# A fused transformer block: earlier mask and copy of one tile, later row stores, a permuted state product, and a loop of four steps written out

### Which function is being tuned?

```python
x = L0_attn_x                                   # (8, 512, 256) float32
h = _layernorm(x) * (1 + ca) + sa
x = x + ga * attention(h)                       # 16 heads of 16
h = _layernorm(x) * (1 + cb) + sb
x = x + gb * ffn(h)                             # 8 experts, top 2, capacity 512

# attention, in chunks of 128 tokens, q and k through elu(.) + 1
scores = where(mask, einsum('bqd,bkd->bqk', qi, ki), 0)
num = einsum('bqk,bkd->bqd', scores, vi) + einsum('bqd,bde->bqe', qi, S)
kcum = cumsum(ki, axis=1) + z[:, None, :]
den = sum(qi * kcum, axis=-1, keepdims=True)
out = num / den
S2 = S + einsum('bkd,bke->bde', ki, vi)
```

### What was edited?

Five things: (1) the loop over pairs of steps is a Python loop, so its four steps are written out on all engines, and the batch numbers in them are constants in place of registers; (2) SyncE issues the row stores of a batch one step later, behind the transfers of `rden`; (3) ScalarE copies the lower part of tile 2 (`lower(attend, 2)`) before `exp_q(front, 0)`; (4) VectorE masks tile 2 before it normalises tile 0; (5) the state product has its columns in another order, and VectorE puts them back as it reads them. With constants, the small extra instruction that `hold` adds behind a wait on a register falls away in the four steps, too.

```diff
+def before(b):
+
+    if not b or isinstance(b.n, int) and b.n == 0:
+        return None
+    return batch(b.h - 1, 1) if b.p == 0 else batch(b.h, 0)
...
-    with eng.Fori(1, last - 1) as i:
+    for i in range(1, last - 1):
         step(batch(i + 1, 0), batch(i, 1), batch(i, 0), batch(i - 1, 1))
         step(batch(i + 1, 1), batch(i + 1, 0), batch(i, 1), batch(i, 0))
...
+                last_route = before(route)
...
                 if attend:
                     rden_to_dram(attend)
+                    rden_to_heads(attend)
                 if early:
                     load_x(early)
-                if attend:
-                    rden_to_heads(attend)
+                if last_route:
+                    rows_of(last_route)
...
-                if route:
-                    sp.wait_ge(S["row_on"], 2 * (route.n + 1))
-                    rows_h(route)
-                    rows_gate(route)
+
+            def rows_of(b):
+                sp.wait_ge(S["row_on"], 2 * (b.n + 1))
+                rows_h(b)
+                rows_gate(b)
...
             def tail(a, r):
+                rows_of(before(r))
                 load_mod(a)
...
                     exp_k(front, 1)
+                if attend:
+                    lower(attend, 2)
+                if front:
                     exp_q(front, 0)
...
                     front_kt(front, 0)
-                if attend:
-                    lower(attend, 2)
...
-                by_head = v_tok[b.p][:, t, :, :].rearrange("p s (d k r) -> p k r s d", k=KH, d=HD)
+                by_pair = v_tok[b.p][:, t, :, :].rearrange("p s (d k r) -> p k s d r", k=KH, d=HD)
                 for k in range(KH):
-                    last = mm(kv_bank[:, k * P:(k + 1) * P].rearrange("p (r s d) -> p r s d", s=2, d=HD),
-                              k_tok[b.p][:, t, k * P:(k + 1) * P], by_head[:, k, :, :, :],
+                    last = mm(kv_bank[:, k * P:(k + 1) * P].rearrange("p (s d r) -> p s d r", s=2, d=HD),
+                              k_tok[b.p][:, t, k * P:(k + 1) * P], by_pair[:, k, :, :, :],
...
-                v.tensor_tensor(state[t % 2][:, :, :],
-                                kv_bank[:, 0:KH * P].rearrange("p (k e) -> p k e", k=KH),
-                                same_head[:, :].unsqueeze(1).to_broadcast([P, KH, P]), ALU.mult)\
+                v.tensor_tensor(state[t % 2][:, :, :].rearrange("p k (r e) -> p k r e", r=GROUPS),
+                                kv_bank[:, 0:KH * P].rearrange("p (k e r) -> p k r e", k=KH, r=GROUPS),
+                                same_head[:, :].rearrange("p (r e) -> p r e", r=GROUPS).unsqueeze(1)
+                                .to_broadcast([P, KH, GROUPS, ROWS32]), ALU.mult)\
...
                     k_max(front, 0)
                 if attend:
+                    mask(attend, 2)
                     normalise(attend, 0)
...
                 if attend:
-                    mask(attend, 2)
                     residual(attend, 1)
```

### What does the profiler show before the change?

The page is one execution under the profiler, slowest core; times in us unless marked ns, Lnnn a source line. Parts: engine busy times, 40 slices in busy tenths (PEclk is TensorE's granted clock), DMA queues, the critical chain, the costliest instruction groups (busy, mean ns, idle before and its releaser), DMA issues.

```text
span 452.1 us, 11123 instructions
## 1 busy us (share of the span) xinstructions
PE 373.8 (83%) x4042; PEld 316.1 (70%) x4042; DVE 302.9 (67%) x880; ACT 224.4 (50%) x395; POOL 229.3 (51%) x295
## 2 busy tenths in 40 slices
PE   3695989989889798697987998998339999999980
PEld 0554868878668577586866876986329999888970
DVE  7572585879687485579759859777835666666640
ACT  1664456755645633475475575245406444444510
POOL 4224052654753542249258256066064888888664
PEclk9998899989979976899999999999758999999996
DMA  8204405406503530650362261167548788877544
GB/s 239 88 0 88 128 2 121 126 8 176 161 2 99 153 90 8 183 155 1 76 197 70 59 184 55 24 200 239 187 123 254 174 200 214 221 181 148 80 46 46
DMA packets 50285, 54.34 MB, mean 120 GB/s; under 512 B 6837, under 2 KB 42550, under 8 KB 50238
## 3 DMA queue, kind: packets, MB, share of 16 engines
q1 hardware_dynamic: 43070, 40.98, 31.6%
q0 software_dynamic: 7168, 12.72, 14.0%
HBM read 31.84 MB, written 17.65 MB: 109 GB/s over the span
## 4 chain that ended last, share of the span: by engine, by line
PE 42%; DMA 13%; DVE 13%; issue 11%; SPq 8%; ACT 6%; POOL 5%; POOLq 1%; DVEq 0%; ACTq 0%
PE bank L1108 5%; PE quad L1164 5%; DMA rden_rows<-rden_flat 4%; PE bank L1086 4%; PE bank L1222 4%; DMA xg<-token_rows,tok_i 3%; PE bank L1193 3%; SPq L443 3%; PE bank L1210 3%; SPq L475 3%; POOL out L724 3%; ACT k_bd L799 2%; DMA rden<-rden_rows 2%; PE quad L1438 2%; PE quad L1439 2%
## 5 line engine op out<-in xcount | busy, mean ns | idle before, releaser
L724 POOL DMA_INDIRECT out<-x,tok_i x32 | 52.4, 1636 | 17.0 <-issue 8.2
L1164 PE MATMUL quad<-qT,k_bd 32*128 32x128 f32 (+1 forms) x1024 | 41.5, 291 | 18.0 <-ACT sT L807 17.1
L1164 PEld LDWEIGHTS quad<-qT,k_bd 32*128 32x128 f32 x1024 | 36.5, 198 | 26.6 <-ACT sT L807 21.5
L713 POOL DMA_INDIRECT xg<-token_rows,tok_i x32 | 35.5, 1108 | 25.0 <-DVE tok_i L1970 13.4
L636 POOL TENSOR_TENSOR x<-x_sb,bo_g 128x256 f32<-128x256 f32 x32 | 22.3, 727 | 49.6 <-DVE in_slot L1819 29.2
L1682 DVE TENSOR_TENSOR sT<-quad,causal_sub 128x512 f32<-128x512 f32 x64 | 40.5, 673 | 5.1 <-PE quad L1164 5.1
L1222 PE MATMUL bank<-wog,oT 128*128 128x256 f32 x128 | 35.8, 404 | 8.2 <-DVE oT L1672 8.2
L807 ACT ACTIVATE sT<-quad 128x256 f32<-128x256 f32 x64 | 23.2, 384 | 37.5 <-DVE sT L1682 37.5
L620 POOL TENSOR_TENSOR kcum<-qT,kcum 128x512 f32<-128x512 f32 x16 | 21.0, 1321 | 38.7 <-DVE qT L1635 21.1
L1000 ACT ACTIVATE in_hi<-quad 128x512 fp32r<-128x512 f32 x32 | 19.1, 598 | 41.4 <-PE quad L1440 41.0
L1438 PE MATMUL bank<-w_hi,in_hi 128*128 128x256 f32 x128 | 37.1, 290 | 0.3 <-DVE in_lo L1986 0.3
(11 more groups left out here) (229 smaller groups left out, 1024.9 us busy)
## 6 DMA issues: line engine op xcount, KB each, us to landing
x_sb<-x SPq DMA_DIRECT2D x8, 512.0 KB, 4.6
v_bd<-v_tok SPq DMA_DIRECT2D x32, 128.0 KB, 2.6
out<-x SPq DMA_DIRECT2D x8, 512.0 KB, 4.3
token_rows<-mod_all SPq DMA_DIRECT2D x8, 512.0 KB, 5.5
w_sb<-w1T SPq DMA_DIRECT2D x8, 512.0 KB, 4.8
w_sb<-w2T SPq DMA_DIRECT2D x8, 512.0 KB, 5.1
token_rows<-h SPq DMA_DIRECT2D x7, 528.0 KB, 3.8
rden<-rden_rows SPq DMA_DIRECT2D x56, 64.0 KB, 2.4
```

The lines of the kernel that those rows point to most:

```text
L713: gp.indirect_dma_start(out=xg[q][:, t, :], out_offset=None, in_=rows, in_offset=bass.IndirectOffsetOnAxis(ap=tok_i[:, 0, at:at + 1], axis=0),
L724: gp.indirect_dma_start(out=out_rows, out_offset=bass.IndirectOffsetOnAxis(ap=tok_i[:, 1, at:at + 1], axis=0), in_=y_sb[q][:, t, :], in_of ...
L1164: last = mm(quad[:, r, to], k_bd[b.p][at, k, 2 * t + c, :, :], qT[b.p][at, k, t * P + c * SUB:(t + 1) * P], start=True, stop=True)
```

### How fast was the old version?

| | before |
|---|---|
| time, median of 3 runs | 453.34 us (447.01 to 455.06) |
| the profiled execution's own time | 453.88 us |
| its span | 452.1 us |
| TensorE busy | 373.8 us (83%) |
| VectorE busy | 302.9 us (67%) |
| ScalarE busy | 224.4 us (50%) |
| GpSimd busy | 229.3 us (51%) |
| the chain that ended last | PE 42%, DMA 13%, DVE 13%, issue 11%, SPq 8%, ACT 6%, POOL 5% |

### Did it help?

Faster: a run takes 4.7% less time than it did.

| | before | after |
|---|---|---|
| median | 454.2 us (4 runs, 447.01 to 455.95) | 428.98 us (4 runs, 427.68 to 430.08) |
| ratio to before | | 0.9528, 95% interval 0.94 to 0.9656 |
| span of the profiled execution | 452.1 us | 428.2 us |

What follows compares the result with a forecast made beforehand. The prediction took TensorE to bound the six middle steps, busy for 42 to 46 us of each stretch of 50. Its terms, 8 + 7 + 4 + 3 = 22 us, taken from 453.3 gave 431 us, between 420 and 444.

Steps and rivals of the forecast that it cites:

- The state product, predicted 8 us: 24 products on TensorE, four records each: 0.93 to about 0.45 us by reading neighbours; 11.5 us of work, 8 on the path.
- The earlier mask and copy of tile 2, predicted 7 us: TensorE's scores wait 17.1 us for ScalarE's copy behind the spreading of keys; moving it earlier gains 7, other gates following.
- the gates behind it: After the scores' wait, TensorE's order has other gates (residual, key sums), so only 7 of 17.1 us were counted.
- The later row stores, predicted 4 us: Output product waits 8.2 us for the normalised tile; reciprocals' store (3.99 us) stands behind 1 MB of row stores; reordering gains 4.
- The loop, predicted 3 us: The loop's one jump back shows as 4.1 us of waiting without any releaser; written out it should go, gaining 3.
- The feared cost of fetching longer code: Part of the rival: in the four steps written out, longer code has to be fetched at about 4 us a step.
- The clock, which the prediction had only as a danger: Part of the rival: a lower granted clock, 0.85 against 0.97 as from 160 us on, eats what is left.
- The rival way to 455 us: Gates behind removed waits, code fetch and lower clock give 455 us; chance within 2% 0.11, slower 0.03.
- the six middle steps: The part of the kernel that changes, taken as six steps of about 35 to 41 us each, bounded by TensorE.

### Why the prediction of 431 us was right in its sum and not in its parts

The main cause of the gain is the earlier mask and copy of attention tile 2. A kernel with only this and the written-out loop took 427.02 us, against 453.45 us for the kernel before and 428.98 for the full change; with the loop written out alone it was 446.57 us. Between these two TensorE's wait for ScalarE's copy fell from 16.4 to 4.0 us and no other wait grew by as much as 2. The full change with the loop kept took 435.68 us, so most of the gain doesn't need the loop written out; tile 2 moved alone, and the mask without the copy, weren't run. Put in one after the other, by the medians: loop 6.9 us, tile 2 19.6, state product 0.5, later row stores -2.5; together 24.5. By the ratios to the kernel before, the loop is about 5 and tile 2 17.6. The last two rest on kernels whose runs overlap in time, for the product on different chips too, so no more is shown than that both are small. The prediction had 3, 7, 8 and 4, together 22. That its 431 us was only 2 us off is luck: terms of 3 and 7 that were too small made up for an 8 and a 4 that gave next to nothing.

**The state product, predicted 8 us.** The mechanism held: with its columns in runs of four neighbours, a group of four matmuls went from 0.93 to 0.45 us, and TensorE was busy 1.05 us less in a step at the same granted clock. The step that failed is "of which I count 8 as lying on the path". With the old product put back into the changed kernel the time was 431.08 us, 2.1 more, with overlapping ranges; and adding the new one to the kernel with loop and tile 2 changed took 427.02 to 426.5. There TensorE's wait for the normalised tile grew from 9.9 to 14.9 us. I read this so, and no run shows it apart: it reached the output product earlier, and the reciprocal sums came through DRAM no earlier. The Trainium skill, "SBUF — State Buffer", under "Door 1: The DMA port swizzle", says that SBUF is read in lines of 16 bytes, four float32, and that an access which goes to a new line each time pays. The old order stepped 32 bytes per element and the new one reads 16 together; the 0.93 and 0.45 us agree, though no run here tried another step.

**The earlier mask and copy of tile 2, predicted 7 us.** The mechanism held: the scores waited 17.1 us in all for ScalarE's copy and wait 4.2 now, in a single wait of the first step with attention. The term was mis-sized: 7 where 17.6 to 19.6 us were measured. I had held back 10 us for the gates behind it. With the old product and the old place of the row stores, none took it: the sum of TensorE's three large waits fell from 26.0 to 13.9 us, and the time by 19.6. With both of those changed, the same waiting is there whether tile 2 is moved or not (19.8 or 19.4 us); putting tile 2 back then cost only 4.8 us. So its worth depends on what else is changed, and taking it out of the finished kernel understates it about fourfold. Which of the two other parts takes most of it wasn't separated; with tile 2 put back it is the waits for the normalised tile and the key-sum product that vanish (12.8 us), which points to the row stores.

**The later row stores, predicted 4 us.** This step failed: the stores moved gave nothing and likely cost 2.5 us. The store of the reciprocals did get shorter (3.99 us before, 1.45 in a step of after), and VectorE's wait for them went from 10.7 us to nothing. But the row stores, issued behind those transfers, took another 6.4 us to land in that step, and GpSimd waited 31.3 us for them before it could write the next rows; the key-sum product behind it came late, and TensorE waited 9.5 us for that. With the stores back at their old place the changed kernel took 426.5 us, 2.5 less, though one of its four runs reaches 429.02 us. The prediction looked at who waits behind the stores in the queue, not at who waits for the stores.

**The loop, predicted 3 us.** Mostly in the jump back, as said: with the loop put back, the step with the jump took 39.3 us where it takes 34.5, 4.16 of it idle on TensorE with no releaser, while the other looped step was as short as a written-out one. The whole term came to 6.7 us on the changed kernel and to 6.9 by medians on the one before (there the ratio of 0.9889, 0.9821 to 0.9958, is rather 5, between 2 and 8); what it holds beside the jump is open. The feared cost of fetching longer code did not come: the four steps now written out take 33.3, 34.5, 33.3 and 33.4 us, and 33.2, 39.3, 32.7 and 34.6 with the loop put back.

**The clock, which the prediction had only as a danger.** It was part of the difference between the profiled executions of before and after. TensorE's granted clock stood at 0.50, the lower of its two levels (1.2 of 2.4 GHz), for some microseconds behind many of its waits. In the kernel before, around its idle time from 155.6 to 158.8 us (the columns are those of the step windows):

```profile
154.00:158.00 4.00, 1.64 (x8) 1.03 (x6) 0.25 (x1) 2.64 (x5) 2.42 (x4) 1.00 0.27 84
159.00:164.00 5.00, 5.00 (x14) 4.06 (x14) 4.41 (x14) 0.51 (x1) 2.08 (x4) 0.50 0.58 181
165.00:168.00 3.00, 3.00 (x38) 2.70 (x29) 3.00 (x3) 1.23 (x2) 1.27 (x1) 1.00 0.01 3
```

Over six steps TensorE was busy for 189.7 us before and 175.6 after, with the same matmuls. By estimate 6 to 8 us of these 14 are the product (1.05 to 1.3 us a step, by steps at a granted clock of 1.00), and the rest, again 6 to 8, is work at the lower clock. By this some of TensorE's waits cost their own length and then part of the work behind them. Not every wait does: with the loop alone written out three of these six steps each had a wait of 1.8 or 1.9 us for the copy and a granted clock of 1.00 throughout. The Trainium skill, "TensorE: Matmul & The Clock Gate", under "HAM oscillation — how this bites in real kernels", describes the same: waiting lowers the clock and the work after it starts slow; the trace agrees, with 3.19 us of waiting ahead of the 0.50 shown. This part of the gain did not come with tile 2. With the loop alone written out, in the fastest of ten runs, TensorE was busy for 179.7 us in the six steps, already 10 less than before; moving tile 2 took that to 179.0 while the steps became 8.9 us shorter. Of the 14.3 us between these two executions the last step behind the six gave 3.3, with TensorE busy for 57.5 and 54.4 us at granted clocks of 0.92 and 0.95, so there some of it is clock. Whether the 10 us belong to the loop or to the spread of the runs is open: the step ahead of the loop, the same code in both, had a clock of 0.95 in the one and 1.00 in the other.

The rival way to 455 us, with the gates behind taking over and code fetched at 4 us a step, had one part of truth: new gates did take over, for the product and the row stores. One reading in the prediction was off: the six middle steps took 33 to 45 us each, not 35 to 41.

### What carries over to other kernels?

Where an engine runs through a fixed order and waits at several gates in each round, a cut in its own work is worth only what the next gate lets through; look first for the wait whose releaser merely stands behind unrelated work on its own engine, as the copy of tile 2 did. Before moving a transfer in a queue, list both who stands behind it and who waits for it to land. And take-outs of the finished kernel don't add up to the gain where parts share a slack: put parts in one by one as well.

### What did the runs show of the hardware that was not expected?

- TensorE idled for 4.1 to 4.2 us at a loop's jump back (4.12 in the kernel before, 4.16 with the loop put back), with nothing that the profile shows to wait for. Apart from the jump, the looped steps were no longer than the written-out ones, within about 1 us (33.25 against 33.35).
- The time of one and the same kernel spread with its granted clock: the 13 runs of the kernel before went from 445.5 us (mean clock 0.923) to 462.81 us (0.900), those with only the loop written out from 441.32 (0.945) to 452.35 (0.912). Once the wait for tile 2's copy was gone too, four runs lay within 1.4 us (clocks 0.931 to 0.955).
- VectorE read the product from PSUM with neighbours 16 bytes apart as fast as in order: 410 against 408 ns for 128 x 256 float32.
